# A four-layer fused kernel: the low-rank merge is begun earlier, six warming products instead of ten, two packs loaded in another order, GpSimd's sums moved

**Profiler page.** One profiled execution on the slowest core, in us unless ns is written; L12 is line 12 of the kernel. 1 busy time (PEld: TensorE's weight loads), 2 busy tenths in 40 slices (PEclk: granted clock), 3 DMA queues, 4 the chain that ended last, 5 costly groups with the idle time before them and its releaser, 6 DMA issues.

```text
span 170.7 us, 3091 instructions; the slowest of 8 cores (169.5 to 170.7 us)
## 1 busy us (share of the span) xinstructions
PE 162.5 (95%) x1299; PEld 138.9 (81%) x1299; DVE 66.3 (39%) x143; ACT 67.4 (39%) x123; POOL 58.9 (34%) x60
## 2 busy tenths in 40 slices
PE   7899999998899999999999999999999999999990
PEld 7745999796799999897898888888888888888870
DVE  1366896067886971560533211101110111101360
ACT  3330545733392723172287073451733523320300
POOL 5000009996830000099319156091470820000000
PEclk9999999999999999999999999999999999999998
DMA  5999988100607000005430511505100000000046
GB/s 179 172 316 315 299 317 217 52 6 12 234 4 248 0 4 0 4 2 182 175 142 0 204 42 15 230 0 184 65 0 0 0 0 4 0 0 0 0 123 123
DMA packets 4253, 16.51 MB, mean 97 GB/s; under 512 B 528, under 2 KB 1296, under 8 KB 3088
## 3 DMA queue, kind: packets, MB, share of 16 engines
q1 hardware_dynamic: 3888, 15.93, 29.3%
q10 hardware_dynamic: 352, 0.40, 1.1%
HBM read 15.27 MB, written 1.05 MB: 96 GB/s over the span
## 4 chain that ended last, share of the span: by engine, by line
PE 91%; DVE 3%; ACT 2%; issue 1%; POOL 0%; ACTq 0%; DVEq 0%; POOLq 0%
PE psum L437 88%; PE psum L525 2%; PE psum L549 1%; DVE not_below L1048 1%; ACT turned_hi L811 1%; ACT turned_hi L823 1%; ACT merge_pack L798 1%; ACT h L764 1%; DVE residual L1073 0%; DVE not_below L1046 0%; PE psum L583 0%; DVE rows L1181 0%; DVE gated L1061 0%; POOL ones L381 0%; DVE above L1051 0%
## 5 line engine op out<-in xcount | busy, mean ns | idle before, releaser
L404 POOL TENSOR_TENSOR piece_lo<-piece_raw,piece_hi 128x512 fp32r<-128x512 f32 x36 | 45.8, 1305 | 55.4 <-ACT piece_hi L794 31.5
L1159 DVE TENSOR_TENSOR hidden_lo<-scratch,hidden_hi 128x512 fp32r<-128x512 f32 x16 | 12.4, 774 | 63.0 <-ACT hidden_hi L900 63.0
L895 ACT ACTIVATE scratch<-psum,later_pack 128x512 f32<-128x512 f32 x16 | 11.0, 689 | 43.7 <-PE psum L437 43.6
L437 PE MATMUL psum<-hidden_hi,piece_lo 128*128 128x512 f32 (+1 forms) x66 | 25.3, 383 | 0.0
L437 PE MATMUL psum<-hidden_hi,piece_hi 128*128 128x512 f32 (+1 forms) x66 | 25.3, 383 | 0.0
L437 PE MATMUL psum<-hidden_lo,piece_hi 128*128 128x512 f32 (+1 forms) x66 | 25.2, 383 | 0.0
L437 PE MATMUL psum<-turned_hi,piece_hi 128*128 128x256 f32 (+1 forms) x112 | 23.3, 330 | 0.3 <-ACT turned_hi L823 0.3
L437 PE MATMUL psum<-turned_lo,piece_hi 128*128 128x256 f32 (+1 forms) x112 | 23.5, 332 | 0.0
L437 PE MATMUL psum<-turned_hi,piece_lo 128*128 128x256 f32 (+1 forms) x112 | 23.2, 329 | 0.0
L794 ACT CAST piece_hi<-piece_raw 128x512 fp32r<-128x512 f32 x36 | 19.8, 621 | 2.1 <-DMA piece_raw<-in_pieces 2.1
L437 PEld LDWEIGHTS psum<-turned_lo,piece_hi 128*128 128x128 f32 x112 | 17.7, 189 | 2.7 <-issue 0.8
(11 more groups left out here) (141 smaller groups left out, 205.3 us busy)
## 6 DMA issues: line engine op xcount, KB each, us to landing
piece_raw<-in_pieces SPq DMA_DIRECT2D x9, 1024.0 KB, 4.8
rows<-in_xr SPq DMA_DIRECT2D x2, 512.0 KB, 10.0
piece_raw<-in_w SPq DMA_DIRECT2D x2, 512.0 KB, 10.2
residual<-in_x SPq DMA_DIRECT2D x2, 512.0 KB, 12.6
merge_pack<-in_merge SPq DMA_DIRECT2D x1, 512.0 KB, 7.1
lora_pack<-in_lora SPq DMA_DIRECT2D x1, 512.0 KB, 16.5
out<-rows SPq DMA_DIRECT2D x2, 256.0 KB, 2.8
merge_pack<-in_merge SPq DMA_DIRECT2D x1, 384.0 KB, 3.5
```

The costliest lines, as they stand in the source:

```text
L404: last = nc.gpsimd.tensor_tensor(part["lo"], raw[:, n % RAW_SLOTS, q], part["hi"].bitcast(F32), ALU.subtract)
L437: return nc.tensor.matmul(dst, lhsT, rhs, start=start, stop=stop)
L895: nc.scalar.activation(hidden[:, f % 2], up_ps(f), ACT.Gelu_apprx_tanh, bias=later[:, LATER["interb"]][:, f:f + 1]).then_inc(gelu, 1)
L1159: nc.vector.tensor_tensor(hid["lo"][:, slot], hidden[:, f % 2], hid["hi"][:, slot].bitcast(F32), ALU.subtract).then_inc(hid_lo, 1)
```

**Timings so far.**

| | us |
|---|---|
| median of 3 runs | 172.96 (172.46 to 173.17) |
| the profiled execution's own time | 172.49 |
| its span in the trace, slowest core | 170.7 |
| spans of the eight cores | 169.5 to 170.7 |
| TensorE matmul busy | 162.5 (95%) |
| VectorE, ScalarE, GpSimd busy | 66.3, 67.4, 58.9 |

**Reference program.**

```python
def cond_mix(x, emb, W0, b0, W1, b1, W2, b2, weight, bias_k):      # L0 and L2
    h = gelu(emb @ W0 + b0)
    h = gelu(h @ W1 + b1)
    att = softmax(h @ W2 + b2)                       # [b, 8]
    agg_w = einsum('bk,koi->boi', att, weight)       # a 32 x 32 mixing matrix a batch
    agg_b = att @ bias_k
    return einsum('boi,bih->boh', agg_w, x) + agg_b[:, :, None]

x = x + L0_ffn(cond_mix(x, ...))    # x @ W.T + bias + sum_e w_e (x A_e^T) Bf_e^T, 16 factors of rank 16
x = x + L1_ffn(conv(x) + context)   # grouped convolution (9 taps), then top-2 gated low-rank deltas
x = x + L2_ffn(cond_mix(x, ...))    # x @ W.T + bias + low-rank adapter by batch
x = x + L3_ffn(conv(x) + context)   # grouped convolution, then 512 -> 2048 -> 512 with gelu
```

**Modification.**

- Six warming products are made before the first pack is awaited, where there were ten.
- The first merging product now stands ahead of the logits (`do_attention`), where it stood behind them; two more stand ahead of the placing of the attention, where one stood. The last of the first factor and the four of the second follow as before.
- The pack "mix_a" is loaded ahead of the second factor pack; the identity and the adapter numbers have left it for a small pack of their own, loaded later, and the last two tiles of the second factor's A are a load of their own too (16 DMAs of SyncE up to the last first-stage pack become 18).
- On GpSimd the sums over the weights of layer 2 come ahead of the wait for layer 1's gates, and the low part of the small adapter weight and the mixing matrix of layer 2 behind it. The adapter's sum is multiplied and kept on its own, ahead of the others.
- One group of layer 0's products moves from between two transposes to behind them.

```diff
-WARM = 10
+WARM = 6
@@ SyncE
             load("second", second[:])
-            load("merge1", merge[:, MERGE["Bf1"].start:])
             load("mix_a", mix_a[:])
+            load("merge1", merge[:, MERGE["Bf1"].start:MERGE["A1"].start + 2 * P])
+            load("merge1b", merge[:, MERGE["A1"].start + 2 * P:])
+            load("turn_pack", turn_pack[:])
@@ GpSimd
             small_low(LORAS, *small_loras)
-            small_low(A2S, *small_a2)
-            pool.wait_ge(agg2_ready, 1)
-            mixing_matrix(nc.gpsimd, 2).then_inc(mix2_ready, 1)
             a2 = later[:, LATER["A2"]].rearrange("p (s f) -> p s f", s=S)
+            pool.wait_ge(loaded["later"], 16)
+            pool.wait_ge(small_split, LORAS)
...
             last.then_inc(w2_summed, 1)
             pool.wait_ge(gated_done, 1)
+            small_low(A2S, *small_a2)
+            pool.wait_ge(agg2_ready, 1)
+            mixing_matrix(nc.gpsimd, 2).then_inc(mix2_ready, 1)
             piece_low(up_piece(0))
@@ TensorE
                 for q in chunks:
-                    if e == 0 and q == 2:
-                        pe.wait_ge(loaded["merge0b"], 16)
+                    if q == 2:
+                        pe.wait_ge(loaded[f"merge{e}b"], 16)
@@ TensorE
             hidden_layer(1, lambda s: h0[:, s, :])
+            merge_rank(0, range(1))
             do_attention()
-            merge_rank(0, range(1))
             pe.wait_ge(loaded["second"], 16)
             product(psum[0:2 * C, PB + 1, 0:B], second[:, SECOND["cw"]], condT).then_inc(ctx_made, 1)
-            merge_rank(0, range(1, 2))
+            merge_rank(0, range(1, 3))
             pe.wait_ge(att_ready, 1)
...
             do_context()
-            merge_rank(0, range(2, S))
+            merge_rank(0, range(3, S))
             merge_rank(1, range(S))
+            pe.wait_ge(loaded["turn_pack"], 16)
             pe.wait_ge(bias_split, 1)
@@ TensorE
             do_back(0, 0)
-            do_z0(1, terms0[10:11])
             do_back(0, 1)
-            do_z0(1, terms0[11:])
+            do_z0(1, terms0[10:])
@@ TensorE
             do_spread()
+            do_a2_sum()
             do_conv(0, 1)
             pe.wait_ge(spread_kept, 1)
             do_gated_turn(0)
-            do_sums(PB)
+            do_w2_sums()
+            pe.wait_ge(a2_sum_kept, 1)
             pe.wait_ge(small_split, LORAS)
             do_delta(0)
```

More of the change, by code:

```diff
@@ L74 @@
     ("in_tile", T), ("place", P), ("cw", 2 * C), ("cw_group", 2 * G), ("cw_pick", QP), ("fside", G))
-MIX_A, MIX_A_W = columns(("mask", NB), ("bk0", MK), ("bk2", MK), ("wk0", C * MK), ("ident", P), ("adapter", 1),
-                         ("in_row", T))
+MIX_A, MIX_A_W = columns(("mask", NB), ("bk0", MK), ("bk2", MK), ("wk0", C * MK), ("in_row", T))
+TURN_PACK, TURN_PACK_W = columns(("ident", P), ("adapter", 1))
 MIX_B, MIX_B_W = columns(("wk2", C * MK), ("lower", E1 * E1))
@@ L138, in program @@
         mix_a = sb("mix_a_pack", [P, MIX_A_W])
+        turn_pack = sb("turn_pack", [P, TURN_PACK_W])
         mix_b = sb("mix_b_pack", [P, MIX_B_W])
@@ L180, in program @@
         chosen = sb("adapter_chosen", [R2, B])
-        loaded = {n: sem(f"{n}_loaded") for n in ("first", "second", "mix_a", "mix_b", "merge0", "merge0b", "merge1", "xr0", "xr1",
+        loaded = {n: sem(f"{n}_loaded") for n in ("first", "second", "mix_a", "mix_b", "merge0", "merge0b", "merge1", "merge1b", "turn_pack", "xr0", "xr1",
                                                   "x0", "x1", "later", "lora", "ids")}
@@ L192, in program @@
         turned, convolved = sem("turned"), sem("convolved")
-        feat_done, sums_done, gated_turned = sem("feat_done"), sem("sums_done"), sem("gated_turned")
+        feat_done, sums_done, gated_turned, a2_sum_done = sem("feat_done"), sem("sums_done"), sem("gated_turned"), sem("a2_sum_done")
         delta, z_done, mid_mixed = sem("delta"), sem("z_done"), sem("mid_mixed")
@@ L199, in program @@
         w0_hi, x_hi, win_kept = sem("w0_hi"), sem("x_hi"), sem("win_kept")
-        gate_exp, gatedT_hi, sums_kept = sem("gate_exp"), sem("gatedT_hi"), sem("sums_kept")
+        gate_exp, gatedT_hi, sums_kept, a2_sum_kept = sem("gate_exp"), sem("gatedT_hi"), sem("sums_kept"), sem("a2_sum_kept")
         x2_hi, z_kept, midT_hi = sem("x2_hi"), sem("z_kept"), sem("midT_hi")
@@ L222, in program @@
         ONES_FILLED, EDGES_FILLED, GROUPS_FILLED, ROWS_FILLED, MID_FILLED = 1, 3, 4, 9, 10
-        ident = mix_a[:, MIX_A["ident"]]
+        ident = turn_pack[:, TURN_PACK["ident"]]
         rank_in = [merge[:, MERGE[f"A{e}"]] for e in range(ER)]
@@ L272, in gatedT_ps, with sums_ps @@
             return psum[0:E1 * R, (PB + 1, PA)[h], 0:HR]
+        def sums_ps(s):
+            return psum[:, PB, s * SUM_W:(s + 1) * SUM_W]
         def up_ps(f):
@@ L597, in do_spread, with do_a2_sum, do_w2_sums @@
                 product(psum[:, PB + 1, :], pick[2][:], bias_rows[:]).then_inc(spread_done, 1)
-            def do_sums(bank):
+            def do_a2_sum():
+                pe.wait_ge(a2_summed, 1)
+                product(psum[0:R2, PC, 0:SUM_W], a2_sum[:], ones[:, 0:SUM_W]).then_inc(a2_sum_done, 1)
+            def do_w2_sums():
                 pe.wait_ge(w2_summed, 1)
[L602 to L605, removed]
+                for s in range(S):
+                    last = product(sums_ps(s), w_sum[:, s * P:(s + 1) * P], ones[:, 0:SUM_W])
                 last.then_inc(sums_done, 1)
@@ L857, in _ @@
             nc.scalar.copy(spread2[:], psum[:, PB + 1, :]).then_inc(spread_kept, 1)
+            act.wait_ge(a2_sum_done, 1)
+            nc.scalar.copy(sums[0:R2, S:S + 1], psum[0:R2, PC, 0:1]).then_inc(a2_sum_kept, 1)
             keep_gated(0)
             act.wait_ge(sums_done, 1)
-            nc.scalar.copy(sums[:, 0:S], psum[:, PB, 0:S * SUM_W].rearrange("p (s f) -> p s f", s=S)[:, :, 0])
-            nc.scalar.copy(sums[0:R2, S:S + 1], psum[0:R2, PB, S * SUM_W:S * SUM_W + 1]).then_inc(sums_kept, 1)
+            nc.scalar.copy(sums[:, 0:S], psum[:, PB, 0:S * SUM_W].rearrange("p (s f) -> p s f", s=S)[:, :, 0])\
+                .then_inc(sums_kept, 1)
             split_x2(0, 0)
@@ L1012, in _ @@
                 weight_low(q)
-            nc.vector.tensor_scalar(chosen[:], count[:], mix_a[0:R2, MIX_A["adapter"]], None, ALU.is_equal)
+            dve.wait_ge(loaded["turn_pack"], 16)
+            nc.vector.tensor_scalar(chosen[:], count[:], turn_pack[0:R2, TURN_PACK["adapter"]], None, ALU.is_equal)
             def residual(h, s, ps, bias, done):
@@ L1131, in _ @@
             dve.wait_ge(sums_kept, 1)
+            dve.wait_ge(a2_sum_kept, 1)
             dve.wait_ge(spread_kept, 1)
@@ L1264, in shared_inputs @@
             "merge0": np.concatenate([bf0[:, 0], a0[:, 0, :2 * P]], axis=1), "merge0b": a0[:, 0, 2 * P:],
-            "merge1": np.concatenate([bf0[:, 1], a0[:, 1]], axis=1), "later": pack(later, LATER),
+            "merge1": np.concatenate([bf0[:, 1], a0[:, 1, :2 * P]], axis=1), "merge1b": a0[:, 1, 2 * P:],
+            "turn_pack": pack(m, TURN_PACK), "later": pack(later, LATER),
             "lora": pack(lora, LORA), "pieces": np.stack(pieces), "w0_0": w0[:, 0:2 * D], "w0_1": w0[:, 2 * D:],
```

**Predicted.** The prediction took TensorE as the bound, with 91% of the chain that ended last. Mixing starting 2.0 us earlier, less 0.2 us for DMAs, gave 172.96 - 2.0 + 0.2 = 171.2 us, range 170.3 to 172.4.

**After the run.** New time over old: 1.0077, so slower.

| | before | after |
|---|---|---|
| median, us | 172.59 (7 runs) | 173.89 (7 runs) |
| ratio of after to before | | 1.0077, 95% interval 1.0054 to 1.010 |
| spans of the eight cores, us | 169.5 to 170.7 | 167.5 to 172.7 |
| mean of the eight spans, us | 170.2 | 170.6 |

The changed kernel is slower by 0.8%. The kernel before was measured again beside it, hence its other median.

What follows compares the result with a forecast made beforehand.

Steps and rivals of the forecast that it cites:

- The late rise: At the start, fewer warming products raise TensorE's clock later; four merging products at half speed cost 3.6 us, giving 174.6; chance 0.07.
- The terms of the start: Before the first mixing product: attention 1.3 us earlier and merge behind it 0.9 us shorter; mixing near 14.4, not 16.4.
- an earlier attention: Six warming products end near 3.8 us; small network starts about 1.6 us earlier, of which 1.3 reaches the attention.
- a shorter merge behind it: Behind the attention, five merging products are left on TensorE where there were six, 0.9 us less.
- The merging product ahead of the logits: Before the attention: the new merging product loses some of the 1.6 us gained, so 1.3 was taken.
- The loads: Further on, layer 2's weight comes by DMA no earlier and two more DMAs cost the queue; 0.2 us taken off.
- GpSimd's sums: Sums over layer 2's weights, moved on GpSimd: ready in time before, so the move is worth nothing by itself.

**Why the prediction was wrong.**

**The main cause.** The change takes away four of ten products of ones that TensorE multiplies before its first data. In the profiled execution of the kernel before, all eight cores ran their first two merging passes at full rate, in 1.10 to 1.13 us. With six products four of eight cores are still at half rate there: two passes of 512 columns take 2.05 us and not 1.10, the next four up to 3.78 and not 1.98. Two more cores had risen and lost the rate again around the first merging product. The metric is the slowest core, so two cores that ran as hoped (167.5 us) count for nothing beside one of 172.7. With the four products put back and all else of the change kept, the kernel took 172.36 us, ratio 0.996 (0.992 to 0.9998), against 1.0077 for the change itself; the kernel before with six and nothing else changed took 175.73, ratio 1.014.

**The step that failed.** The prediction let the small network start 1.6 us earlier and then priced every merging pass at full rate, 14.4 us for the start of the mixing and 171.2 us for the kernel. The rate at that point was taken over from the kernel before, though it was made by the very products that were taken away. The late rise was named as the way to a loss, with four merging products at half speed and 174.6 us, but given 7 in 100. In the traces three products (six passes) ran at half rate on the worst cores, and the kernel took 173.89. The mechanism named as the rival was the real one.

**What it costs, from two cores of one execution.** Core 3 starts mixing 4.51 us after core 0 (19.03 less 14.52). Of this 1.48 had built up when the first merging product started (7.43 against 5.95): light products at half rate, and the factor's scaling, which ended late. The two passes add 0.94 (2.04 less 1.10), the next four 1.80 (3.78 less 1.98), the small products between them the remaining 0.29.

**The terms of the start.** Mixing was to start at 14.4 us, 2.0 less than before, made up of 1.3 from an earlier attention (1.6 at the small network, some of it lost again) and 0.9 from a shorter merge behind it. The start was met on the two cores that had full rate: 14.52 and 14.39 us, against 16.24 and 15.67 on the same cores before, 1.7 and 1.3 less. The merge gave its 0.9 (4.56 us for 5.42). The attention did not give 1.3 even there: its placing came 0.9 and 0.4 earlier. The 1.6 was too large for two reasons. In the kernel before six of eight cores ended the ten products earlier than the 5.62 us of the core that was read, from 4.84 us on, as the rate rose within them; with six the first pack lands behind them on four cores, so the small network starts 0.5 to 1.7 us earlier, 1.1 in the mean.

**The merging product ahead of the logits.** It was taken to cost the attention 0.3 us. At half rate it stood 2.04 us in front of the logits; and its wait for a factor scaled late left TensorE idle for 1.2 us on two cores, which then fell from full to half rate. Still it is no loss as a whole: with six products and the old order the kernel took 175.48 us, more than the change. At full rate the new order leaves ten passes behind the attention and not twelve, 4.56 us for 5.42.

**The loads.** 0.2 us were set aside for two more DMAs. With ten products and the old merge order, that is, with the new order of the loads and of GpSimd's work, the ratio is 0.997 (0.993 to 1.001): no cost shows.

**GpSimd's sums.** "Worth nothing by itself" came out about true, but not for its reason, that the sums were ready in time. In the kernel before they slowed VectorE in the chain to layer 1's gates: operations of 32 elements took up to 1.2 us each beside the sums, 0.19 when alone, and TensorE waited 0.6 to 1.1 us for the gates. After, one operation fewer is slowed and the wait is gone, 1.0 us. But GpSimd's later work then stood beside VectorE's making of a low part, 2.6 us for two operations that had taken 0.69 each, and TensorE waited 0.6 to 0.7 us for that. From the start of the mixing to the end of TensorE's last product both kernels take 149.7 us in the median of the cores. To the end of the span they take 154.0 and 153.3 us in the mean. Half of that difference lies behind TensorE's last product, and the other half on three cores of the kernel before, one with the longest wait for the gates and two where the granted clock fell to 0.50 for about 3 us between 46 and 49 us. No run undid this part alone, so its share is read from traces only.

**What stays open.** What exactly the chip wants to see before it raises the rate, and how long a lull it forgives, the runs don't settle: eight products left three of eight cores slow, wholly or in part, and in a run with ten and the old merge order one core was slow as well. Nor do they show how often ten fail. In two of nineteen further executions of the kernel before, one single core had a mean granted clock of 0.971 and a span of 174.1 us, much like the two cores that lost the rate in the kernel before with six products (0.971, 174.3 and 174.5). Their traces weren't kept, so where the clock fell in them isn't shown.

**What to carry to other kernels.**

A product that computes nothing may be carrying the rate of all that follow it; before one is removed, the passes behind it have to be priced at both rates, on every core. Where the slowest core sets the metric, a saving that comes true on some cores and turns into a loss on the others is a loss, and one core's trace doesn't show which kind it is. When work is moved, look at what runs beside it in its old place and in its new one, as well as at who waits for it: a wait that is gone from one list may have come back under another name.

**What the runs showed of the hardware.**

- The profile's granted clock shows TensorE's half rate after a fall, but not before the first rise: on core 3 of the changed kernel 1.00 stood beside passes of 0.85 us and of 0.43 us alike, while core 5, which fell, read 0.50 from 8 us on. Before the first rise the spacing of equal passes shows it.
- The rate reached is a matter of the core and the execution: with six warming products the same core ends at 167.6 us in one execution and 171.7 in the next.
- A rise can be lost within microseconds: core 6 of the changed kernel ran two passes in 1.10 us at 7.02 and, after small products of 16 columns and less, the next four in 3.65 from 8.46. In the kernel before with six products a core that had lost it stayed at half rate for over 9 us, with TensorE busy nearly all the time.
- VectorE's operations of 32 elements took up to 1.2 us, six times their 0.19, while GpSimd worked on 128x512 tiles. On core 3 before each of the two ended within 0.1 us of the end of one of GpSimd's additions.
